# Four weights prepared in two halves each, with their sums ahead of the low spectra

### What does this kernel compute?

```python
x_hat = fft(x)
q = x @ Wq;  k = fft(x @ Wk);  v = fft(x @ Wv)
attn = cumsum(conj(fft(q)) * k * v, axis=-2)
x_hat = x_hat + attn
source = x @ Ws
t_args = conj(fft(source)) * x_hat
target = fft(x @ Wt)
tr = concatenate([t_args.real, t_args.imag], -1)
h = relu(tr @ W1 + b1) @ W2 + b2
x_hat = x_hat + target * complex(h[..., :d], h[..., d:]) - fft(source) * t_args
x = layernorm(x + real(ifft(x_hat)))
# then silu(x @ gate) * (x @ up) @ down with 4-bit weights, RMS norm, residual, layer norm
```

### Which lines change?

Each of weights 1 to 4 is loaded by two transfers, and summed, subtracted, rounded and split in two halves (128x512) each. The two sums of weight 1 are issued around the last chunk of weight 0, the two sums of weight w + 2 between the first two and the last two low spectra of weight w. `zfix0` is issued after the sums (4, 1) of the first feed-forward tile, and no longer ahead of step 4.

```diff
         def chunks(w):
-            return [slice(k, k + 1) for k in range(KT)] if w == 0 else [slice(0, KT)]
+            return [slice(k, k + 1) for k in range(KT)] if w == 0 else [slice(0, KH), slice(KH, KT)]
...
+            def load_weight(w):
+                for h, ks in enumerate(chunks(w)):
+                    sp.dma_start(raw(w)[:, ks], wT[w, :, ks]).then_inc(ld_w[w][h], 16)
...
             for w in range(1, len(WEIGHTS)):
-                pool.wait_ge(w_hi[1], made(w))
-                nc.gpsimd.tensor_tensor(wbuf_half(w, 1, 1, slice(0, KT)), wraw(w, 1, slice(0, KT)),
-                                        wbuf_half(w, 0, 1, slice(0, KT)).bitcast(F32), ALU.subtract
-                                        ).then_inc(w_lo[1], 1)
+                for i, ks in enumerate(chunks(w)):
+                    pool.wait_ge(w_hi[1], made(w, i))
+                    nc.gpsimd.tensor_tensor(wbuf_half(w, 1, 1, ks), wraw(w, 1, ks), wbuf_half(w, 0, 1, ks).bitcast(F32),
+                                            ALU.subtract).then_inc(w_lo[1], 1)
...
-                    if i + 1 < KT:
-                        weight_sum(0, i + 1)
+                    weight_sum(*((0, i + 1) if i + 1 < KT else (1, 0)))
                     weight_lo(0, 0, i)
                     weight_lo(0, 1, i)
...
+            weight_sum(1, 1)
             for w in range(len(WEIGHTS)):
                 if w + 1 < len(WEIGHTS):
-                    weight_sum(w + 1, 0)
+                    weight_lo(w + 1, 0, 0)
                     weight_dif(w + 1, 0)
-                    weight_lo(w + 1, 0, 0)
+                    weight_lo(w + 1, 0, 1)
+                    weight_dif(w + 1, 1)
+                    spectral_lo(w, range(KH))
+                    if w + 2 < len(WEIGHTS):
+                        weight_sum(w + 2, 0)
+                        weight_sum(w + 2, 1)
+                    spectral_lo(w, range(KH, KT))
...
-                spectral_lo(w)
+                    spectral_lo(w, range(KT))
...
                         scaled_sum(t, j, g, first)
+                        if first and (j, g) == (4, 1):
+                            extra(NT, ["zfix0"])
...
                         row_lo(t, SPLIT_AT[j])
-                        extra(NT, ["zfix0"])
...
-                if k == 0 or w == 0:
-                    pe.wait_ge(w_lo[p], made(w, k))
+                if k % KH == 0 or w == 0:
+                    pe.wait_ge(w_lo[p], made(w, k if w == 0 else k // KH))
```

More of the change, by code:

```diff
@@ L311, in build @@
         ld_chunk = [sem(f"ld_w0_{k}") for k in range(KT)]
-        ld_w = [None] + [sem(f"ld_w{i}") for i in range(1, len(WEIGHTS))]
+        ld_w = [None] + [[sem(f"ld_w{i}_{h}") for h in range(2)] for i in range(1, len(WEIGHTS))]
         ld_stage, ld_u, ld_g, ld_res = sem("ld_stage"), sem("ld_u"), sem("ld_g"), sem("ld_res")
@@ L450, in chunks, with made @@
         def chunks(w):
-            return [slice(k, k + 1) for k in range(KT)] if w == 0 else [slice(0, KT)]
-        def made(w, i=0):
-            return i + 1 if w == 0 else KT + w
-        W_MADE = KT + len(WEIGHTS) - 1
+            return [slice(k, k + 1) for k in range(KT)] if w == 0 else [slice(0, KH), slice(KH, KT)]
+        def made(w, i=-1):
+            return sum(len(chunks(v)) for v in range(w)) + i % len(chunks(w)) + 1
+        W_MADE = made(len(WEIGHTS) - 1)
         dft_raw = praw[:, 0]
@@ L491, in _ @@
                 sp.dma_start(raw(0)[:, k], wT[0, :, k]).then_inc(ld_chunk[k], 16)
+            def load_weight(w):
+                for h, ks in enumerate(chunks(w)):
+                    sp.dma_start(raw(w)[:, ks], wT[w, :, ks]).then_inc(ld_w[w][h], 16)
             for w in (1, 2):
-                sp.dma_start(raw(w), wT[w]).then_inc(ld_w[w], 16)
+                load_weight(w)
             sp.dma_start(stage[:, :], xT[0]).then_inc(ld_stage, 16)
-            sp.dma_start(raw(3), wT[3]).then_inc(ld_w[3], 16)
+            load_weight(3)
             sp.dma_start(consts[:, :], cst).then_inc(ld_cst, 16)
@@ L501, in _ @@
             sp.wait_ge(w_dif, made(0, KT - 1))
-            sp.dma_start(raw(4), wT[4]).then_inc(ld_w[4], 16)
+            load_weight(4)
             def spill(t):
@@ L1193, in weight_sum @@
                 ks = chunks(w)[i]
-                dve.wait_ge(ld_chunk[i] if w == 0 else ld_w[w], 16)
+                dve.wait_ge(ld_chunk[i] if w == 0 else ld_w[w][i], 16)
                 if w:
-                    dve.wait_ge(w_lo[0], made(w - 1, KT - 1))
+                    dve.wait_ge(w_lo[0], made(w - 1, i if w > 1 else 2 * i + 1))
                 tt(wraw(w, 0, ks), raw_half(w, 0, ks), raw_half(w, 1, ks), ALU.add).then_inc(w_sum, 1)
@@ L1201, in weight_dif @@
                 if w >= 2:
-                    dve.wait_ge(w_lo[1], made(w - 2, KT - 1))
+                    dve.wait_ge(w_lo[1], made(w - 2, i if w > 2 else 2 * i + 1))
                 tt(wraw(w, 1, ks), raw_half(w, 0, ks), raw_half(w, 1, ks), ALU.subtract).then_inc(w_dif, 1)
@@ L1209, in weight_lo, with spectral_lo @@
                    ).then_inc(w_lo[p], 1)
-            def spectral_lo(w):
-                for k in range(KT):
+            def spectral_lo(w, ks):
+                for k in ks:
                     n = KT * w + k
```

### What does the profiler show before the change?

How to read it: one execution, slowest core, us unless ns; L and a number is a source line. 1 busy time by engine, 2 the same in 40 slices (tenths; PEclk the granted TensorE clock), 3 DMA queues, 4 the chain that set the end, 5 groups by cost and what they waited for, 6 DMA issues and landing times.

```text
span 939.8 us, 12361 instructions
## 1 busy us (share of the span) xinstructions
PE 926.3 (99%) x4270; PEld 695.7 (74%) x4270; DVE 655.0 (70%) x1123; ACT 417.9 (44%) x710; POOL 207.9 (22%) x179
## 2 busy tenths in 40 slices
PE   8999999999999999999999999999999999999996
PEld 6988888888888888888888888886556555555553
DVE  7968888989877667112411346677988798798697
ACT  5623224232335445222523254655446646655546
POOL 1400000000220000720072000001763344334443
PEclk9999999999999999999999999999999999999998
DMA  7133120124786101110211021215321221201102
GB/s 295 58 122 112 68 90 22 67 112 138 257 296 202 36 1 46 45 45 1 90 45 45 0 89 54 88 31 174 77 58 41 73 68 46 76 15 49 43 1 90
DMA packets 44146, 76.70 MB, mean 82 GB/s; under 512 B 20288, under 2 KB 23232, under 8 KB 43072
## 3 DMA queue, kind: packets, MB, share of 16 engines
q1 hardware_dynamic: 39488, 59.30, 19.1%
q0 software_dynamic: 4608, 16.78, 5.2%
HBM read 50.90 MB, written 20.97 MB: 76 GB/s over the span
## 4 chain that ended last, share of the span: by engine, by line
PE 94%; DVE 2%; POOL 1%; issue 1%; ACT 1%; DMA 0%; SPq 0%; DVEq 0%; POOLq 0%; ACTq 0%
PE ps L1783 26%; PE ps L1781 26%; PE ps L1782 26%; PE ps L1945 8%; PE ps L1946 7%; DVE praw L1615 1%; DMA ev<-wT_d 0%; DVE wrk L1197 0%; POOL wrk L707 0%; DVE wrk L1203 0%; POOL arena L750 0%; POOL act_h L746 0%; DVE wrk L1463 0%; POOL wrk L714 0%; DVE arena L1208 0%
## 5 line engine op out<-in xcount | busy, mean ns | idle before, releaser
L1615 DVE SCALAR_TENSOR_TENSOR praw<-ps,gus,praw 128x512 f32<-128x512 f32 x264 | 184.3, 745 | 36.2 <-PE ps L1946 34.5
L1289 DVE TENSOR_TENSOR hid<-act_h,hid 128x512 fp32r<-128x512 f32 x64 | 45.4, 709 | 178.1 <-ACT hid L876 178.1
L1781 PE MATMUL ps<-rhs,arena 128*128 128x512 f32 x416 | 162.1, 390 | 0.0
L1782 PE MATMUL ps<-rhs,arena 128*128 128x512 f32 x416 | 162.0, 389 | 0.0
L1783 PE MATMUL ps<-rhs,arena 128*128 128x512 f32 x416 | 161.9, 389 | 0.0
L870 ACT ACTIVATE act_h<-ps,consts 128x512 f32<-128x512 f32 x64 | 44.1, 688 | 192.2 <-PE ps L1783 190.1
L851 ACT ACTIVATE ev<-ps 128x512 f32<-128x512 f32 x96 | 56.7, 597 | 142.3 <-PE ps L1783 119.9
L746 POOL TENSOR_TENSOR act_h<-act_h,praw 128x512 f32<-128x512 f32 x43 | 56.1, 1306 | 264.5 <-ACT act_h L1023 254.1
L1781 PE MATMUL ps<-arena 128*128 128x512 f32 (+1 forms) x224 | 113.5, 507 | 0.6 <-DVE arena L1220 0.2
L1781 PE MATMUL ps<-hid,arena 128*128 128x512 f32 x256 | 100.2, 391 | 0.0
L1782 PE MATMUL ps<-hid,arena 128*128 128x512 f32 x256 | 99.6, 389 | 0.0
(11 more groups left out here) (220 smaller groups left out, 1772.0 us busy)
## 6 DMA issues: line engine op xcount, KB each, us to landing
raw_w<-w_d POOLq DMA_DIRECT2D x32, 512.0 KB, 5.2
stage<-xT_d SPq DMA_DIRECT2D x4, 1024.0 KB, 4.8
spill_t<-wrk SPq DMA_DIRECT2D x8, 512.0 KB, 3.1
spill_g<-ev SPq DMA_DIRECT2D x8, 512.0 KB, 3.7
spill_u<-wrk SPq DMA_DIRECT2D x8, 512.0 KB, 2.6
stage<-spill_t SPq DMA_DIRECT2D x4, 1024.0 KB, 6.1
stage<-spill_u SPq DMA_DIRECT2D x8, 512.0 KB, 3.8
stage<-spill_g SPq DMA_DIRECT2D x8, 512.0 KB, 4.6
```

The lines of the kernel that those rows point to most:

```text
L1289: tt(hid[:, j % 2, 1], act_h[:, :], hid[:, j % 2, 0].bitcast(F32), ALU.subtract).then_inc(dve_b, VB.step(f"lo{j}"))
L1615: stt(acc(t, j, i), ps[:, bank[first][name, j, g]], gus[:, 2 * j + i, g:g + 1], acc(t, j, i), ALU.mult, ALU.add).then_inc(dve_c, VC.step(f ...
L1781: nc.tensor.matmul(o, w_h, x_h, start=first, stop=False)
L1782: nc.tensor.matmul(o, w_h, x_l, start=False, stop=False)
```

### How fast was the old version?

| | before |
|---|---|
| time, median of 3 runs | 941.84 us (941.09 to 941.88) |
| the profiled execution | 941.88 us, span 939.8 us, mean granted clock 0.995 |
| PE busy | 926.3 us (99%) |
| DVE busy | 655.0 us (70%) |
| ACT busy | 417.9 us (44%) |
| POOL busy | 207.9 us (22%) |
| chain that ended last | PE 94%, DVE 2%, POOL 1%, issue 1%, ACT 1% |

### Faster or slower?

Run time stayed within half a per cent, up by 0.39%.

The changed kernel takes 945.8 us (median of 6 runs, 944.03 to 945.92) beside 941.86 us (941.09 to 941.96) for the kernel before on the same chips: ratio 1.0039, 95% interval 1.0028 to 1.0049: slower by 0.39%. The profiled execution took 945.91 us with a span of 944.1 us (before 941.88 and 939.8), so the spans differ by 4.3 us.

A forecast was written before the change was run, and what follows sets the result against it. The prediction took VectorE to decide when the first projection starts: +1.5 us for its later start, about +1.6 us for half clock, -0.3 us for the moved fix, rounded down to +2.5 us, giving 944.3 us, range 941.0 to 945.7.

The forecast's parts named there:

- TensorE reaches the second weight without the wait of 1.8 us: At the second weight: halves start its sum about 0.9 us earlier, and TensorE gets there at about 14.3 us.
- VectorE idles 0.55 us in each of four weights, +2.2 us: VectorE's second low spectrum waits for ScalarE, which rounds the next weight's difference first: 0.55 us four times, +2.2 us.
- Twelve more instructions cost 0.6 us: VectorE in the weights: twelve more instructions from halving, about 0.05 us each, +0.6 us.
- 0.2 us won at the start: VectorE at the start of the weights: 0.2 us gained, set against the added costs.
- VectorE's end 1.9 us later: VectorE's work on the weights: added idle time and instructions less two gains make it end 1.9 us later.
- the 0.7 us of an old gap: VectorE in the second weight: an old gap of about 0.7 us counted as a gain against the added costs.
- The first projection starts 1.5 us later, with TensorE done by 40.3 us: First projection: starts at about 42.5 us, +1.5 us; TensorE, done with the weights by 40.3 us, waits 2.2 us.
- Half clock follows this wait and costs 1.6 us: Behind TensorE's new 2.2 us wait ahead of the first projection: half clock expected, about 1.6 us more lost.
- The moved fix gives 0.3 us: First feed-forward tile: the moved fix takes most of TensorE's 0.4 us wait, -0.3 us.
- The strongest way to the other side: Rival: ScalarE and VectorE interleave without gaps, TensorE keeps early start and full clock, 939.2 us; chance of any faster result 0.17.

### Why was the prediction right, and where it was not?

The forecast was slower, by 2.5 us, to 944.3 us. The median is 945.8 us, 3.9 us more than the 941.86 us of the kernel before, and 0.1 us above the stated range (941.0 to 945.7); by the ratio of 1.0039 on the 941.84 us of before it would be 945.5 us. Its direction held, and so did the chain of its mechanism: a gap on VectorE ahead of the second low spectrum, a later first projection, half clock behind TensorE's wait. It missed a second cost on VectorE, the sums that GpSimd holds up, and charged one that does not exist.

- **Main cause.** ScalarE rounds the second half of a difference ahead of the spectrum's second block, and VectorE has to wait for that block. With ScalarE's order alone mended, halves, transfers, early sums and moved fix kept, the kernel took 940.09 us, 5.7 us less than the changed kernel and 1.4 us less than the one before it (941.48 us in that comparison). Mending that one order removes the whole loss: the gap itself (4 x 0.66 us), the late sums that GpSimd holds up (3 x 0.5 us), and the long wait of TensorE ahead of the projection (1.98 us, then 0.65 us), behind which the clock fell. The sums' part of it hangs on a close race: in the mended kernel they start within about 0.01 us of GpSimd's second subtraction, and it is GpSimd that is held up.
- **"TensorE reaches the second weight without the wait of 1.8 us": right.** The first low half was done at 14.2 us (14.1 predicted), and TensorE did not wait there, nor did its clock fall there.
- **"VectorE idles 0.55 us in each of four weights, +2.2 us": right, somewhat small.** The trace has 0.58 us idle and 0.66 us from start to start, 2.6 us in all.
- **"Twelve more instructions cost 0.6 us": wrong, as is "0.2 us won at the start".** With both costs gone, VectorE's cycle for a weight in halves is 6.01 us, and in whole pieces it was 6.11 us (25.33 to 31.44 us). In sum halves cost nothing here. The term took a quarter of the duration of a group of four (2.52 us) for the distance of single starts, which is 0.60 us. At the start nothing was won: VectorE's first low spectrum starts at 15.94 us, and at 15.95 us before.
- **What the sum lacked: the failed step.** The prediction counted VectorE's end 1.9 us later; it came 2.95 us later: 2.6 us for the gaps and 1.5 us for the sums, less the 0.7 us of an old gap and some 0.1 us a weight. It left out that the first sum of weights 2 to 4 (the third to fifth weight) would start while GpSimd's second subtraction ran. That sum reads two operands in SBUF, and took 1.18 us in place of 0.68 us. With GpSimd's subtraction cut to 8 of 128 columns and nothing moved, the pair of sums took 1.28 us in place of 1.78 us and the projection started 1.6 us earlier. The Trainium skill has the rule on the page "SBUF — State Buffer", section "Who interferes with whom": a VectorE instruction with two SBUF inputs contends with a GpSimd instruction that reads SBUF, and the second to come is blocked until the first is done. The traces agree in both directions: VectorE's sum ends 0.55 us after GpSimd does; and with ScalarE's order mended, where the sums are not held up, GpSimd's two subtractions take 4.03 us in place of 2.88 us. VectorE's low spectra, which read one operand from PSUM, run beside GpSimd in 0.68 us.
- **"The first projection starts 1.5 us later, with TensorE done by 40.3 us": right in kind, too small.** It started 2.83 us later, and TensorE was done at 41.9 us, so the new wait was 1.98 us and not 2.2 us.
- **"Half clock follows this wait and costs 1.6 us": right in four of six runs.** In the profiled one the clock was 0.50 from 45 to 48 us. With the wait filled by unused products the projection ran at 2.4 GHz from the start, and the stretch behind it was 1.69 us shorter. But it does not follow in every run: of the changed kernel's six runs four lie at 945.8 to 945.9 us and two at 944.0 to 944.2 us.
- **"The moved fix gives 0.3 us": right in size, for another reason.** The one-row instruction took 0.67 us in place of 1.76 us and TensorE's wait of 0.4 us went. With the fix alone moved TensorE was 0.8 us ahead there, but 15 us later it waited 0.54 us for a low half from GpSimd, so only 0.2 us came off the stretch behind the first projection, as with the whole change.

The strongest way to the other side, ScalarE and VectorE interleaving without gaps (939.2 us), did not happen in this kernel; it is near what ScalarE's mended order gave, at 940.09 us.

### What carries over to other kernels?

When a step is cut in halves, walk through every engine's order, not only that of the engine whose wait is to go: a half that one engine makes just ahead of an older result's turn puts the helper's work on it in front of that result. And where VectorE works beside GpSimd, note for each VectorE instruction how many operands it reads from SBUF and what GpSimd is doing when it starts; a shift of half a microsecond decided here which of the two engines waited. An early start of TensorE is worth nothing until the last thing that it waits for, here the low spectrum ahead of the first projection, comes earlier too; and 0.8 us won at one wait of TensorE left 0.2 us behind the next, which had not been there before.

### What did the hardware show that was not expected?

- Half clock behind a wait of about 2 us is a matter of the run. The projection stood behind a wait of 1.97 to 2.00 us in three kernels. With the sums moved behind all four low spectra, eight of ten runs took 943.2 to 943.4 us and two 944.8 and 945.3 us; with GpSimd's subtraction cut to 8 of 128 columns, five took 942.6 to 942.8 us and five 944.2 to 944.6 us; of the changed kernel four of six were at the higher level. The levels lie 1.7 to 1.8 us apart on average, close to what half clock cost in the profile (1.69 us); the mean granted clock of the span was 0.995 or 0.996 in each of the eleven upper runs and 0.997 or 0.998 in each of the fifteen lower ones. With the changed kernel's wait filled by unused products, all six runs had 0.997 or 0.998. Behind waits of 1.37 us (ScalarE's order mended and the sums moved, ten runs) and 0.65 us (the order mended alone, the eight runs of 939.9 to 940.5 us) no such second level appeared. What decides between the levels in a kernel that waits about 2 us was not tried and stays open. The Trainium skill, page "TensorE: Matmul & The Clock Gate", section "What's actually happening", says that what the gate counts by is not restarted with the kernel, so that the point of the change varies. The two levels agree with that, but no run here shows that it is the reason.
- A one-row VectorE subtraction (1x512, both operands in SBUF) took 1.76 us in the kernel before, where it started at 670.21 us beside GpSimd's multiplication at 669.69 us (1.74 us, to 671.43 us) and ended 0.54 us after it, and 0.67 us in the changed kernel, where it started at 676.10 us and GpSimd's instruction had ended at 676.00 us. The row of before:

```profile
670.21 1.76 DVE L1463 TENSOR_TENSOR wrk<-wrk,stage 1x512 f32<-1x512 f32 x1
```
